# A graph network kernel: when the stores of x[target] are issued

**Profiler page.** The page is one execution under the profiler, slowest core; times in us unless marked ns, Lnnn a source line. Parts: engine busy times, 40 slices in busy tenths (PEclk is TensorE's granted clock), DMA queues, the critical chain, the costliest instruction groups (busy, mean ns, idle before and its releaser), DMA issues. The chain is left out here.

```text
span 3840.6 us, 59364 instructions
## 1 busy us (share of the span) xinstructions
PE 3128.3 (81%) x15098; PEld 2233.3 (58%) x15249; DVE 3252.1 (85%) x8099; ACT 2253.9 (59%) x5539; POOL 2750.8 (72%) x2757
## 2 busy tenths in 40 slices
PE   5669929999979888888888888889899998766663
PEld 3432214444447777767777677777777777644552
DVE  7889927777769999989999899999899999998883
ACT  2210018888867666666666666667666666444452
POOL 7777746777757777677777577776576666777776
PEclk8779959999989999999999999999999999888787
DMA  7973497888856666656666566666555555333331
GB/s 95 124 87 54 59 109 228 238 244 235 243 160 160 157 153 153 149 138 153 155 150 152 137 151 155 154 151 160 132 136 133 134 133 131 106 113 118 110 107 57
DMA packets 714045, 548.80 MB, mean 143 GB/s; under 512 B 434422, under 2 KB 590673, under 8 KB 713711
## 3 DMA queue, kind: packets, MB, share of 16 engines
q1 hardware_dynamic: 625903, 444.35, 47.5%
q0 software_dynamic: 87808, 100.64, 13.8%
HBM read 328.56 MB, written 218.81 MB: 143 GB/s over the span
## 5 line engine op out<-in xcount | busy, mean ns | idle before, releaser
L592 POOL DMA_INDIRECT early<-table,src_row x1176 | 1177.8, 1001 | 500.5 <-issue 370.7
L802 PE MATMUL psum<-gate_w,early 128*128 128x256 f32 x3136 | 743.1, 380 | 0.0
L819 PE MATMUL psum<-dense,gate_pair 128*128 128x256 f32 x1960 | 531.5, 395 | 169.6 <-ACT dense L965 169.6
L802 PEld LDWEIGHTS psum<-gate_w,early 128*128 128x128 f32 x3136 | 599.0, 191 | 118.1 <-issue 1.6
L819 PEld LDWEIGHTS psum<-dense,gate_pair 128*128 128x128 f32 x1960 | 366.4, 194 | 257.8 <-ACT dense L965 210.1
L592 POOL DMA_INDIRECT early<-edge_rows,edge_idx x392 | 377.5, 963 | 184.7 <-issue 160.9
L1356 DVE TENSOR_TENSOR_SCAN early<-early,psum 64x512 f32<-64x512 f32 x392 | 496.0, 1265 | 14.2 <-PE psum L789 12.5
L659 POOL DMA_INDIRECT out_dram<-msgb,rep_idx x392 | 413.6, 1055 | 128.9 <-issue 128.2
L592 POOL DMA_INDIRECT early<-xm,src_node x392 | 387.2, 988 | 149.7 <-issue 119.2
L592 POOL DMA_INDIRECT msgb<-x_dram,early x392 | 390.3, 996 | 119.4 <-issue 119.0
L826 PE MATMUL psum<-dense,gate_pair 128*128 128x256 f32 x980 | 336.1, 426 | 157.3 <-DVE dense L1399 155.3
(11 more groups left out here) (198 smaller groups left out, 6879.0 us busy)
## 6 DMA issues: line engine op xcount, KB each, us to landing
dense<-table SPq DMA_DIRECT2D x487, 128.0 KB
early<-run_mask SPq DMA_DIRECT2D x196, 256.0 KB
table<-early SPq DMA_DIRECT2D x147, 256.0 KB
early<-table SPq DMA_DIRECT2D x147, 256.0 KB
table<-dense SPq DMA_DIRECT2D x146, 256.0 KB, 3.8
table<-dense SPq DMA_DIRECT2D x292, 128.0 KB
xm<-dense SPq DMA_DIRECT2D x98, 260.0 KB, 3.9
early<-slot_x SPq DMA_DIRECT2D x98, 256.0 KB, 3.0
```

Source lines behind the costliest of these rows:

```text
L592: pool.indirect_dma_start(out=o, out_offset=None, in_=rows, in_offset=bass.IndirectOffsetOnAxis(ap=idx, axis=0)).then_inc(s, 16)
L802: mm = nc.tensor.matmul(slot_gates[k % 2][:, u, :], X[k % 2][:, u * P:(u + 1) * P], gate_w[:, :], start=False, stop=(u == 3), skip_group_c ...
L819: mm = nc.tensor.matmul(bank[5][:, g * BW:(g + 1) * BW], gate_pair[:, g * P:(g + 1) * P], hTb[m % 3], start=True, stop=True)
```

**Starting point.**

| | us |
|---|---|
| median of 3 runs | 3824.64 |
| lowest, highest | 3819.73, 3829.75 |
| profiled execution, its own time | 3842.32 |
| its span | 3840.6 |
| TensorE busy | 3128.3 (81%) |
| VectorE busy | 3252.1 (85%) |
| ScalarE busy | 2253.9 (59%) |
| GpSimd busy | 2750.8 (72%) |

**Computes.**

```python
i, j = edge_index            # i = src (the target of the sum), j = dst
msg_base = relu(edge_attr @ W1.T + b1) @ W2.T + b2
for _ in range(4):
    msg = msg_base * h[j]
    agg = segment_sum(msg, i, num_segments=N)
    h = gru_cell(agg, h, W_ih, b_ih, W_hh, b_hh)
x = layernorm(x + h)
```

**Change tried.** In the histogram, iteration i of the queue's loop issues the stores of x[target] up to number 22 + 5 * (i - MLP_SORT) // 2 instead of i // 2 - 1. Ahead of the dense pass the queue goes on to number 47 instead of 49, and the last two are issued one in each unit of the dense pass from unit 5 on. MLP_SORT is the number of MLP groups that TensorE has started when the sort ends.

```diff
-XI_BEFORE = GROUPS
+XI_BEFORE = 47
+XI_UNIT = 5
...
                 sp.dma_start(rows_of(i)[:, :, 0:XROW], v3(base_st[i % 3], GT)).then_inc(S[f"base_stored{i % 3}"], 16)
-                while xi_at < i // 2 - 1:
+                while xi_at < (i // 2 - 1 if i < MLP_SORT else 22 + 5 * (i - MLP_SORT) // 2):
                     store_xi(xi_at)
                     xi_at += 1
...
-                if xi_at < GROUPS:
+                if n >= XI_UNIT and xi_at < GROUPS:
                     store_xi(xi_at)
                     xi_at += 1
```

**Estimate beforehand.** It took the store queue ahead of the dense pass as the bound: 48 us gained there, 44 to 48 reaching the end, 45 taken, giving 3780 us, 3764 to 3795 in 8 cases of 10.

**Outcome.** Run time went down by 0.97%.

The changed kernel takes 3793.8 us, the median of 8 runs (3784.61 to 3807.9), against 3834.26 us for the kernel before, also over 8 runs (3819.73 to 3843.85). The ratio is 0.9903, 95% interval 0.9885 to 0.992: about 37 us gained, 31 to 44 by the interval; the two medians lie 40.5 us apart. The kernel before had 3 runs when the prediction was made, with a median of 3824.64 us; its 8 runs give 3834.26, which is 9.6 us more. The traced execution took 3795.85 us with a span of 3794.1 us, against 3840.6 us before.

A forecast was written before the change was run, and what follows sets the result against it.

The forecast's parts named there:

- The cause of the gain: Ahead of the dense pass: 26 queued stores, 78.70 us, hold back its loads and first xm store; 48 us removable.
- what ends the run: Ahead of the dense pass: ten stores at 3.03 us, 30 us; group 46's gathers done near 495 us.
- the pass's resumption: Dense pass: queue reaches it at about 502 us, xm store lands about 9 us later, at 511 instead of 560.
- From the hole to the end: From the fourth group, near 562 us, GpSimd gathers without a break, so 44 to 48 us should reach the end.
- No cost in the histogram: Histogram: the 14 stores moved there meet a DMA share of 0.42, so no cost is expected.
- The slower rival: Histogram, 330 to 477 us: added stores starve MLP loads; stretched by half, 73 us cost, 3853 us; slower given 0.02.

The follow-up runs named there:

- second trace: The whole change run once more, unaltered, against the kernel before: 3801.54 us against 3842.64, ratio 0.9895; its traced execution took 3790.14 us, with no long gather.

**Why the prediction had the cause right and the end of the run wrong.**

**The cause of the gain.** The prediction said that a run of 26 stores of x[target] in the sync engine's queue keeps the dense pass's loads and stores waiting, and that moving most of them into the histogram closes the hole. That is what happened: the run went from 26 stores in 78.70 us to 8, ScalarE's wait for the first store to xm fell from 55.13 us to 17.68 us (4.24 us in a second trace), and the kernel gained 1.0%, 37 us by the ratio of 0.9903 (31 to 44), where 45 were forecast. The two halves were also run alone: moving stores into the histogram without the two late ones gave a ratio of 0.9934; holding back the last two without the histogram's new pace gave 0.999, not distinguishable from no gain. The late half pays only when the early half has made the run short, because only then do the last gathers decide its end: with the early half in place, the last two groups in the run made it 61.80 us long instead of 44.62.

**The step that failed: what ends the run.** The prediction let the run end by its own length, ten stores at 3.03 us each, and held that the gathers would not delay it: "group 46's gathers [...] are done near 495 us". But 495 us is when GpSimd has issued them, in an execution in which none was held up; the store waits for their data. In both traces of the changed kernel the run's last store left the queue only when group 46's data were in: at 501.10 us in one, after a wait of 5.8 us, and at 510.75 us in the other, after 9.7. In the second of these one gather of x[target] took 18.50 us, group 46's last gather started at 508.35 us instead of 494.03, and the dense pass went on at 518.61 us, 7.6 us after the 511 predicted.

**A part that came out by luck.** The prediction put the queue at the dense pass's loads near 502 us and the pass's resumption at 511 us; the trace without a long gather has 501.7 and 508.99 us. But the sum behind it was not what happened. It left ten stores for the run; the histogram issues 39 of the 49 stores, not 37, so that with two held back only 8 were left. Six of them were out by 489.5 us, and the queue then waited 11.0 us for the gathers of groups 45 and 46. A count too high and an arrival too early cancelled each other.

**What a late arrival costs.** Four of the seven traces taken, of four different kernels, have a gather of about 18.5 us, so it is no effect of the change; but the change makes it cost something. When GpSimd's gathers were held back until the histogram's tile 72, the kernel before kept its time (ratio 0.9998), since its run of stores ended later anyway; the changed kernel's dense pass went on 19.3 us later than in its trace without a long gather and its traced span was 18.6 us longer, while its ratio went to 0.9912. As an estimate from the two traces, a long gather costs the changed kernel 518.61 - 508.99 = 9.6 us.

**How much of the miss this explains.** Against the trace of the kernel before, the dense pass goes on 41.1 us earlier in the changed kernel's trace with a long gather and 50.7 us earlier in the one without. The medians lie 40.5 us apart in the first timing and 41.1 us in the second, close to the trace with a long gather. Which of the untraced executions had one isn't known, so it stays open whether long gathers alone make the difference. Of the 13.8 us between the 3780 us forecast and the 3793.8 measured, 9.6 are the kernel before, whose three runs at the time gave 3824.64 us and whose eight give 3834.26; the smaller gain makes up the other 4.2.

**From the hole to the end.** The prediction let 44 to 48 us reach the end because GpSimd then gathers without a break. That reason is not what carries the gain: the dense pass takes 547 to 548 us from its resumption to the next stage's first gather in all seven traces, before and after, also where GpSimd kept a break of 16.05 us, and that gather waits at least 26.8 us for a store of the pass.

**No cost in the histogram.** This was right. Between 384 and 480 us the DMA share rose from 0.42 to 0.72, and GpSimd did 75 operations as before; in the second trace of the changed kernel the dense pass's first transpose came at 493.97 us, against 493.93 before. The slower rival, a stretched histogram, did not appear.

**What to carry to other kernels.**

A queue that issues in program order turns a burst of unhurried stores into a wait for everything behind it; look for the stretch ahead in which the DMA share is low, and issue the stores there as their data comes in. Once the burst is gone, look for what had been hidden behind it: here the gathers' end, which cost nothing before, became part of the path, and with it their variation from one execution to the next. Size such a gain from the later of the two, the queue's length and its data's arrival; take the arrival from the landing of the data, not from the end of the issue, and from more than one trace.

**What the runs showed of the hardware.**

One gather that GpSimd issues took 18.50 to 18.54 us in four traces and never more than 1.77 us in the other three, always in the first tiles of the histogram. In the first trace of the changed kernel, VectorE has no pause in that time, and its run of comparisons ends just before the gather does (VectorE's timeline):

```profile
280.88 0.24 DVE L1215 TENSOR_SCALAR early<-early 128x128 bf16<-128x128 f16 x1
281.04 0.41 DVE L1216 TENSOR_SCALAR early<-early 128x784 bf16<-128x784 f16 x1
282.67 0.25 DVE L1215 TENSOR_SCALAR early<-early 128x128 bf16<-128x128 f16 x1 [1.22 <-PE psum L720]
```

VectorE's last operation ends at 281.45 us and the gather at 281.57, 0.12 us later. In the other three traces with a long gather the distance is 0.12 us too. The Trainium skill's page "SBUF — State Buffer", section "SBUF: two separate sides", says that a VectorE operation in a two-port mode keeps GpSimd from the port pair that they share, so that it cannot write the descriptors of its DMAs. By the section "A bandwidth-pool intuition that's wrong (but worth ruling out)" of the same page of the Trainium skill, the DMA is held until about 115 ns after VectorE's end. The 0.12 us of these traces agree; whether the comparisons run in a two-port mode no run here shows. In the kernel before, the same unbroken run of comparisons let gathers through at 1.21 us each:

```profile
280.83 1.21 POOL L592 DMA_INDIRECT msgb<-x_dram,early  x1 [0.30 <-issue]
282.35 1.21 POOL L592 DMA_INDIRECT msgb<-x_dram,early  x1 [0.30 <-issue]
283.86 1.17 POOL L592 DMA_INDIRECT msgb<-x_dram,early  x1 [0.30 <-issue]
```

What decides between the two in one execution stays open; no run took VectorE's operations away, so the cause of the long gather is argued from its end and not shown.
